# Attention with the positional products formed apart from the scores, and a reordered head loop

**Profiler page.** One profiled execution on the slowest core, in us unless ns is written; L12 is line 12 of the kernel. 1 busy time (PEld: TensorE's weight loads), 2 busy tenths in 40 slices (PEclk: granted clock), 3 DMA queues, 4 the chain that ended last, 5 costly groups with the idle time before them and its releaser, 6 DMA issues.

```text
span 223.5 us, 4353 instructions
## 1 busy us (share of the span) xinstructions
PE 205.6 (92%) x1538; PEld 158.1 (71%) x1543; DVE 158.9 (71%) x364; ACT 132.4 (59%) x233; POOL 78.3 (35%) x75
## 2 busy tenths in 40 slices
PE   7998999998657999999999999999999889789993
PEld 2456676776557888778888888888888566379973
DVE  4378473688898589968777777777786867894323
ACT  5167657878557587676767676767662332554520
POOL 0006980025246011962535353535342303470000
PEclk9999999999999999999999999999999999999998
DMA  6999405948670000043323332320200000000003
GB/s 177 339 344 299 187 0 123 209 97 161 128 235 0 3 0 0 16 182 74 115 71 121 80 108 76 112 90 5 92 3 0 0 4 0 0 3 0 0 3 94
DMA packets 28066, 19.84 MB, mean 89 GB/s; under 512 B 23696, under 2 KB 25040, under 8 KB 27920
## 3 DMA queue, kind: packets, MB, share of 16 engines
q1 hardware_dynamic: 28048, 19.61, 30.8%
HBM read 15.90 MB, written 3.70 MB: 88 GB/s over the span
## 4 chain that ended last, share of the span: by engine, by line
PE 73%; DVE 13%; DMA 4%; ACT 4%; issue 3%; POOL 1%; SPq 1%; DVEq 0%
PE banks L611 17%; PE banks L613 16%; PE banks L612 16%; PE banks L625 4%; PE banks L963 3%; PE banks L721 3%; PE banks L635 2%; DMA rel_sb<-rel_dram 2%; PE banks L619 2%; PE banks L985 2%; PE banks L772 2%; PE banks L865 1%; DMA comb_dram<-comb_t 1%; DVE stats L1260 1%; DVE onehot L1343 1%
## 5 line engine op out<-in xcount | busy, mean ns | idle before, releaser
L504 ACT ACTIVATE banks<-banks,b 128x512 f32<-128x512 f32 x64 | 40.3, 662 | 17.0 <-PE banks L613 14.7
L1186 DVE TENSOR_TENSOR hid_lo<-banks,hid_hi 128x512 fp32r<-128x512 f32 x64 | 40.9, 679 | 0.0
L1195 DVE CAST hid_hi<-banks 128x512 fp32r<-128x512 f32 x32 | 21.9, 684 | 14.7 <-ACT banks L504 14.7
L319 POOL TENSOR_TENSOR w_lo<-raw,w_hi 128x1024 fp32r<-128x1024 f32 x8 | 19.2, 2402 | 25.1 <-ACT w_hi L515 24.2
L337 POOL TENSOR_TENSOR acc<-acc,scaled 128x512 f32<-128x512 f32 x15 | 19.5, 1297 | 18.9 <-DVE scaled L1235 18.8
L611 PE MATMUL banks<-xt_hi,w_hi 128*128 128x512 f32 x64 | 25.7, 401 | 0.0
L611 PE MATMUL banks<-hid_hi,w_hi 128*128 128x512 f32 x64 | 25.4, 397 | 0.2 <-DVE scaled L1235 0.2
L613 PE MATMUL banks<-xt_hi,w_lo 128*128 128x512 f32 x64 | 25.5, 398 | 0.0
L613 PE MATMUL banks<-hid_hi,w_lo 128*128 128x512 f32 x64 | 25.3, 396 | 0.0
L612 PE MATMUL banks<-hid_lo,w_hi 128*128 128x512 f32 x64 | 25.3, 395 | 0.0
L612 PE MATMUL banks<-xt_lo,w_hi 128*128 128x512 f32 x64 | 25.3, 395 | 0.0
(11 more groups left out here) (204 smaller groups left out, 425.2 us busy)
## 6 DMA issues: line engine op xcount, KB each, us to landing
raw<-moe SPq DMA_DIRECT2D x8, 512.0 KB, 4.9
comb_bc<-comb_dram SPq DMA_DIRECT2D x8, 512.0 KB, 4.4
m<-moe SPq DMA_DIRECT2D x1, 2060.0 KB, 8.7
rel_dram<-pos_sb SPq DMA_DIRECT2D x8, 256.0 KB, 3.1
rel_sb<-rel_dram SPq DMA_DIRECT2D x16, 128.0 KB, 3.5
x_in<-x_cols SPq DMA_DIRECT2D x2, 512.0 KB, 6.3
rel_dram<-pads SPq DMA_DIRECT2D x4, 256.0 KB, 6.9
qw<-qkv_w SPq DMA_DIRECT2D x1, 768.0 KB, 8.5
```

Of the source, the lines that this page charges most:

```text
L319: pool.tensor_tensor(w_lo[j][:], raw[j][:], w_hi[j][:].bitcast(F32), ALU.subtract)\
L504: act.activation(bank[ft][:], bank[ft][:], ACT.Silu, bias=b1[j][:, ft:ft + 1]).then_inc(S["silu"], 1)
L1186: dve.tensor_tensor(hid_lo[:, c, ft], bank[ft][:], hid_hi[:, c, ft].bitcast(F32), ALU.subtract)\
L1195: dve.tensor_copy(hid_hi[:, c, 2 * pair + 1], bank[2 * pair + 1][:]).then_inc(S["h_hi"], 1)
```

**Old kernel.**

| | us |
|---|---|
| median of 3 runs | 224.78 (224.04 to 224.88) |
| the profiled execution | 225.37 |
| its span in the trace | 223.5 |
| PE busy | 205.6 (92%) |
| DVE busy | 158.9 (71%) |
| ACT busy | 132.4 (59%) |
| POOL busy | 78.3 (35%) |

**Task.**

```python
proj = jnp.einsum('bsx,xAnh->Abnsh', x, qkv)
q, k, v = (proj[0], proj[1], proj[2])
q = q + q_bias[:, None, :]
a = jnp.einsum('bnqh,bnkh->bnqk', q, k) * scale
emb = jnp.einsum('sf,fnh->nsh', sins, positional)
pos_scores = jnp.einsum('bnqh,nvh->bnqv', q, emb) * scale
a = a + relative_causal_reshape(pos_scores)
a = a + mask
a = jax.nn.softmax(a, axis=-1)
o = jnp.einsum('bnqk,bnkh->bqnh', a, v)
o = o.reshape(b, s, HEADS * HEAD_SIZE)
return o @ out_w + out_b
```

**Change tried.** Positions and scores of a tile become separate runs of 64-column matmuls, into a PSUM bank each. Each run is in two halves, one for each image; the second half waits for the first, and other work of TensorE stands between them. The positions of tiles 0 and 1 come behind the query projections and the first key projection; the other projections, positions and scores are interleaved, and all of them, tile 7's too, precede the head loop. Each of ScalarE's copies is split accordingly and reordered among the others, and value and query copies move between VectorE and ScalarE (four of eight value copies on each). On VectorE the softmax steps of a tile are interleaved with those of its neighbours, and the residual additions come later in its order. In the head loop the output projection of the last tile comes ahead of the first `up`; the transposes of the normalized second half come ahead of the router, whose filler matmuls go from four to two. The order of the write and read back of positions, GpSimd's first pieces and the layout of the attention's buffers change too. The core of the diff:

```diff
-def qkv_bank(n):
-    return (0, 1, 2, 3, 5, 6)[n % 6] if n < 12 else 4 + n % 4
+Q_BANK = ((0, 1, 2, 3), (2, 3, 5, 6))
+K_BANK = ((5, 6, 0, 1), (0, 1, 3, 5))
+V_BANK = (6, 0, 6, 0, 3, 5, 6, 0)
+POS_BANK = (7, 4, 7, 4, 4, 2, 1, 7)
+QK_BANK = (3, 5, 1, 7, 7, 4, 2, 1)
+XT1_BANK = 2
+Q_FULL = ((1, 2, 3, 4), (11, 12, 13, 14))
+K_FULL = ((5, 6, 7, 8), (15, 16, 17, 18))
+V_FULL = (9, 10, 19, 20, 21, 22, 23, 24)
...
+            def copy_pos(t):
+                act.wait_ge(S["pos_full"], t + 1)
...
-                act.activation(pos_sb[:, t % NREL].rearrange("p (b n) c -> p b n c", b=2), both[:, :, :, 1], ACT.Copy)\
+                act.activation(pos_sb[:, t % NREL].rearrange("p h c -> p (h c)"), bank[POS_BANK[t]][:], ACT.Copy)\
                     .then_inc(S["pos_ready"], 1)
...
-                act.activation(score[:, t % NS].rearrange("p n b j -> p b n j"), both[:, :, :, 0], ACT.Copy)\
+            def copy_qk(t):
+                act.wait_ge(S["scores_full"], t + 1)
+                act.activation(score[:, t].rearrange("p n b j -> p (n b j)"), bank[QK_BANK[t]][:], ACT.Copy)\
                     .then_inc(S["qk_ready"], 1)
...
+            first_weights(0)
+            act.wait_ge(S["in_small"], 16)
+            for np_ in range(NP):
+                copy_q(0, np_)
+            copy_pos(0)
+            copy_pos(1)
+            first_weights(1)
+            act.activation(wg_hi[:], sml[:, WG0:WG0 + E0], ACT.Copy).then_inc(S["gate_w_hi"], 1)
+            turned_hi(1, XT1_BANK, slice(HALF, TOK))
+            copy_qk(0)
+            copy_pos(2)
+            copy_qk(1)
+            copy_pos(3)
+            copy_qk(2)
+            copy_q(1, 2)
+            copy_q(1, 3)
+            copy_qk(3)
...
+            copy_qk(7)
+            copy_v(6)
+            copy_v(7)
...
+                if t == 6:
+                    exps(7)
                 if t >= 1:
                     act.wait_ge(S["heads_full"], t)
                     if t >= 4:
...
                         act.activation(heads_t[:, (t - 1) % 3, :, b2 * L:(b2 + 1) * L],
                                        bank[5 + b2][:, 0:NP * L].rearrange("p (n i) -> p n i", n=NP), ACT.Copy)\
                             .then_inc(S["heads_t"], 1)
-            def silus(e, c, j):
+                if t in (1, 2):
+                    exps(t + 3)
+                if t == 4:
+                    exps(6)
+            turned_hi(2, 2, slice(0, HALF))
+            act.activation(spare[:, 2:3], mhalf[:, 0:1], ACT.Silu).then_inc(S["table"], 1)
...
+            def heads_of(t, half, to_bank, keys, ready, what):
+                if half:
+                    pe.wait_ge(S["half_full"], firsts[what, t])
+                for np_ in range(NP):
+                    if not half:
+                        ready(t // TH, np_)
+                    img, h = 2 * t + half, 2 * np_ + half
+                    for n2 in range(2):
+                        rows, to = slice(n2 * HD, (n2 + 1) * HD), (n2 ^ half) * L
+                        last = mm(bank[to_bank][to:to + L, h * L:(h + 1) * L], q_sb[rows, np_, img],
+                                  k_emb[rows, np_, keys(img)], start=True, stop=True)
+                if half:
+                    last.then_inc(S[what], 1)
                 else:
...
+                    firsts[what, t] = len(firsts) + 1
+                    last.then_inc(S["half_full"], 1)
+            def positions(t, half):
+                heads_of(t, half, POS_BANK[t], lambda img: B, q_copied, "pos_full")
+            def scores(t, half):
+                heads_of(t, half, QK_BANK[t], lambda img: img, k_copied, "scores_full")
             keep_busy(6, 7)
             turn(0, 0, 7, xn)
             keep_busy(6, 0)
-            project(0)
+            pe.wait_ge(S["xt_lo"], 1)
+            pe.wait_ge(S["qkv_w_lo"], 1)
+            for np_ in range(NP):
+                project_q(0, np_)
+            pe.wait_ge(S["qkv_w_lo"], 2)
+            pe.wait_ge(S["h_ready"], 1)
+            pe.wait_ge(S["ln_out"], TH)
+            project_k(0, 0)
             pe.wait_ge(S["emb_ready"], 1)
-            turn(0, 1, 4, xn)
-            scores(2)
-            project(1)
+            positions(0, 0)
+            positions(1, 0)
+            positions(0, 1)
+            positions(1, 1)
+            pe.wait_ge(S["h_ready"], 2)
+            pe.wait_ge(S["ln_out"], 2 * TH)
+            project_k(0, 1)
+            project_k(0, 2)
+            project_k(0, 3)
+            turn(0, 1, XT1_BANK, xn)
+            scores(0, 0)
+            pe.wait_ge(S["pos_ready"], 1)
+            positions(2, 0)
+            scores(0, 1)
+            positions(2, 1)
+            scores(1, 0)
+            pe.wait_ge(S["pos_ready"], 2)
+            positions(3, 0)
+            scores(1, 1)
+            positions(3, 1)
+            pe.wait_ge(S["qkv_w_lo"], 3)
+            project_v(0)
+            scores(2, 0)
+            project_v(1)
+            scores(2, 1)
...
+            project_v(2)
+            pe.wait_ge(S["qk_ready"], 4)
+            scores(4, 0)
+            project_v(3)
+            scores(4, 1)
+            pe.wait_ge(S["pos_ready"], 5)
+            scores(5, 0)
...
+            pe.wait_ge(S["pos_ready"], 7)
+            scores(7, 0)
+            pe.wait_ge(S["v_ready"], 3)
+            project_v(6)
+            scores(7, 1)
+            pe.wait_ge(S["v_ready"], 4)
+            project_v(7)
...
+            def mix_heads(t):
+                pe.wait_ge(S["heads_t"], 2 * (t + 1))
+                if t == 0:
+                    pe.wait_ge(S["pos_ready"], NT)
+                else:
+                    pe.wait_ge(S["h1_ready"], t)
+                for np_ in range(NP):
+                    last = mm(bank[7][:, 0:X], heads_t[:, t % 3, np_], sml[:, WO + np_ * X:WO + (np_ + 1) * X],
+                              start=np_ == 0, stop=np_ == NP - 1)
+                last.then_inc(S["mixed_full"], 1)
+            for t in range(NT + 2):
                 if 1 <= t <= NT:
                     pe.wait_ge(S["normed"], t)
...
                     for np_ in range(NP):
                         last = pe.transpose(bank[4][:, np_ * P:(np_ + 1) * P],
                                             score[:, (t - 1) % NS, np_].rearrange("p b j -> p (b j)"), ident)
                     last.then_inc(S["probs_turned"], 1)
-                if t == 2:
-                    scores(7)
-                if 3 <= t:
-                    pe.wait_ge(S["heads_t"], 2 * (t - 2))
-                    if t == 3:
-                        wait_item(23)
-                    else:
-                        pe.wait_ge(S["h1_ready"], t - 3)
-                    for np_ in range(NP):
-                        last = mm(bank[7][:, 0:X], heads_t[:, (t - 3) % 3, np_], sml[:, WO + np_ * X:WO + (np_ + 1) * X],
-                                  start=np_ == 0, stop=np_ == NP - 1)
-                    last.then_inc(S["mixed_full"], 1)
-                if t == NT:
-                    pe.wait_ge(S["qk_ready"], NT)
-                    turn(1, 0, 2, xn)
+                if t >= 2:
+                    mix_heads(t - 2)
+                if t == NT + 1:
+                    pe.wait_ge(S["xt_lo"], 3)
+                    up(0, 0, 0, first=True, parts=(0,))
                 if 1 <= t <= NT:
                     pe.wait_ge(S["probs_t"], t)
-                    if t > TH:
-                        pe.wait_ge(S["v_ready_act"], 2)
-                    pe.wait_ge(S["v_ready"], 4 if t <= TH else 6)
+                    if t <= TH:
+                        pe.wait_ge(S["v_ready"], 4)
+                    else:
+                        pe.wait_ge(S["v_ready_act"], 4)
...
                     for np_ in range(NP):
...
                                           v_sb[keys, t - 1, h * HD:(h + 1) * HD],
                                           probs_t[keys, (t - 1) % 2, np_, of:of + L], start=True, stop=True)
                     last.then_inc(S["heads_full"], 1)
+                if t == NT:
+                    pe.wait_ge(S["qk_ready"], NT)
+                    turn(1, 0, 2, xn)
...
+            turn_h1(0)
+            pe.wait_ge(S["h1_ready"], NT)
+            turn(1, 1, 7, xn)
             pe.wait_ge(S["gate_w_lo"], 1)
             for t in range(NT):
                 if t == TH:
-                    turn_h1(0)
-                    pe.wait_ge(S["h1_ready"], NT)
-                    turn(1, 1, 7, xn)
                     turn_h1(1)
                     pe.wait_ge(S["ones_made"], 1)
                     mm(bank[4][:, NT * E0:NT * E0 + E1], ones[:], sml[:, WG1:WG1 + E1], start=True, stop=True)\
                         .then_inc(S["gate_mean_full"], 1)
                     pe.wait_ge(S["h_lo"], 1)
-                    keep_busy(4, 0)
+                    keep_busy(2, 0)
...
-                dve.tensor_tensor(score[:, t % NS], score[:, t % NS], rel_sb[:, t % NREL].rearrange("p (b n) j -> p n b j", b=2),
```

(175 more changed lines are left out.)

149 lines of the change are left out of this document (60 added, 89 removed).

**Effect.** New time over old: 1.0368, so slower.

The changed kernel took 233.16 us (median of 4 runs, 231.76 to 233.82), beside 224.83 us for the kernel before: the ratio is 1.0368, 95% interval 1.0313 to 1.0423, so 8.3 us slower. The prediction was 222.9 us.

The account below looks back on a forecast made before the run. VectorE was taken to pace the middle of the head loop. Loop start 4.8 us later, loop 6.0 us shorter, so last heads 1.2 us earlier; fewer fillers 0.7: 1.9 us less, 222.9 us, range 219.3 to 226.3.

Parts of the forecast that it names:

- 17.7 us forecast: Head loop, first transposes to last heads: 16.9 us for eight steps plus 0.8 for exponentials between ScalarE's copies, against 23.7 before.
- 4.8 us more forecast: Ahead of the head loop: products 2.8 us more, tile 7's products 1.0, alternations 1.0; loop start 55.3 instead of 50.5.
- the forecast gain of 0.7 us: Behind the last heads: two fewer fillers of 0.43 us each give about 0.7 us.
- VectorE sets the pace of the loop before: Middle of the head loop, 60 to 66 us: VectorE busy 5.86 of 6.00 us, TensorE 3.04; softmax work moves into the projections.
- the step that failed first: Head loop: all eight steps near 2.11 us, what TensorE and ScalarE need for one tile; 16.9 us in all.
- The round trip of positions: Ahead of the head loop: the change sends positions out earlier; no cost was put on their queue.
- The price of the products: Ahead of the loop: a tile's products as two 64-column runs take 1.38 us instead of 1.02, 2.8 more for eight tiles.
- seven more alternations: Ahead of the loop: some seven more switches between 64-row and 128-row work, estimated at 0.15 us each, 1.0 us.
- tile 7's 1.0: Tile 7's products, once inside the head loop, now precede it and add 1.0 us there.
- The strongest way to the other side: TensorE in order: sixteen second halves and many bank waits stall 0.3 us each, 4.8 us, giving 227.7; chance of slower 0.26.

**Why the prediction was wrong.**

The prediction was 222.9 us; the kernel takes 233.16, against 224.83 before. The main cause of the slowdown is that TensorE's stretch ahead of the head loop, projections and small products, grew from 26.14 to 35.10 us, 8.96 us; TensorE is busy in 35.00 of the 35.10 us. The loop behind it, which was to pay for this, didn't get shorter: from the start of the first transposes to the start of the last heads 22.97 us before, 23.87 after. Of the 10.3 us between forecast and measurement, 6.9 lie in the loop (17.7 us forecast to the end of the last heads, 24.6 measured) and 4.2 in the stretch (4.8 us more forecast, 8.96 measured); behind the loop the forecast gain of 0.7 us came to 0.9.

- **VectorE sets the pace of the loop before, and the change relieves it.** This part held: over the whole loop VectorE is busy 15.49 of 24.56 us after, 20.46 of 23.66 before.
- **So all eight steps were to run at 2.11 us, the fastest step of the loop before (the step that failed first).** The 2.11 us belonged to an order in which a tile's output projection stood two tiles behind. The change projects the tile whose heads have just been formed. With the queue order of before put back into the changed kernel, five steps took 2.56 us each: TensorE waits for the copy of the heads, and from the transposes to the projection passes 0.84 us instead of 0.50 (0.19 us of it idle, by the profile). The last two took 3.69 us, since VectorE's residual additions stand ahead of the last reciprocals and wait for TensorE. Relieving the engine that set the pace uncovered a ring of three engines: the loop took 22.3 us in that run, 4.6 us more than forecast. An attempt to undo both waits by reordering the loop closed another ring (235.1 us), so what the loop could reach stays open.
- **The round trip of positions was taken as early and free.** The change issues each write behind the read of its predecessor, and from tile 4 on the round trips follow one another at 5.1 us: tile 7's positions were copied by 57.2 us, written from 61.67 and added at 70.90. In the changed kernel the chain of waits that ended last runs through this queue from 46 to 71 us. The kernel before with this queue order alone took 231.4 us (229.6 to 234.2). Yet with the old order put back into the changed kernel the loop took 22.3 us instead of 24.6 and the time was 232.75 us, no clear gain: the chain then runs through TensorE's stretch and the loop's own ring, and a fall of TensorE's clock behind the router took back 1.6 us in the profiled execution.
- **The price of the products (the term that was mis-sized).** I took 1.38 us a tile from the heads, 64 columns in 0.69 us, and 1.0 us for seven more alternations. The runs of products take 15.3 us after (from the first matmul of each run to the next projection), 1.9 us a tile, against 7.2 us for seven tiles before (without 0.5 us in which a projection waited for VectorE): 8.1 of the 8.96 us, where the forecast had 3.8 for the same two terms (2.8, where eight times 0.36 is 2.9, and tile 7's 1.0). The other 0.9 us is near the 1.0 put down for the alternations. The heads keep all four 64x64 blocks of the array at work; the change's products don't. A half run, one image into one bank, uses two. In the kernel before, the split into 64 columns with images alternating left the time at 225.0 us; with one image after the other, the same split took 229.4. The order of images alone, with the matmuls of 128 columns, took 227.6. So twice as many matmuls of half the columns are free, and working through one image at a time costs 4.6 us there. Alternating images also alternates banks, and no run separates blocks from banks; but a bank is not limited to one matmul at a time, as one image's matmuls already take half the time per column (0.029 us for 64) of whole-array ones (0.12 us for 128), and alternating doubles the rate again. The Trainium skill, "TensorEngine Tiling (Array Packing)", under Key Properties, has different tiles of the array load weights and multiply in parallel; the trace agrees, with 37 matmuls at work in 0.35 us when images alternate, against 18 when they don't.
- **The strongest way to the other side was named with the wrong mechanism.** I priced stalls of the second halves at 0.3 us each, which no run shows, and left the 227.7 us that this gave outside the range. Added to the split in the kernel before, the waits changed nothing (229.7 against 229.4 us), as other work stands in between, and the profile of the changed kernel lists no wait of TensorE in the stretch. The Trainium skill, same page, Gotcha 1, says that different row tiles can't access the same PSUM bank at once; in this width the trace does not agree, since the two matmuls of a half run work on both row halves of the array, write the two halves of one bank's partitions, and ran side by side at the pace just given. Both images of a bank write the same partitions, and no run tries them there without the wait. What costs is the order, one image at a time, and not the wait.
- **The way back was not shown.** In the changed kernel with the old queue order, nine pairs of opposite half runs issued together gave 233.0 us, no gain: a pair fell from 0.97 to 0.69 us, but TensorE then waited for copies and for first halves. That one image at a time costs 4.6 us is shown in the kernel before; that the same price fills the longer stretch is read from the trace after; what it would give back there is open.

**What to carry to other kernels.**

Matmuls that use a 64x64 block of the array should alternate over all four blocks within a run, in two banks as here: with one image after the other the same matmuls ran at half the rate (18 matmuls at work in 0.35 us instead of 37). The changed kernel, whose bank layout asks for this order, paid 1.9 us a tile instead of 1.0. When the busiest engine of a loop is relieved, look for the ring that comes next (who waits for whose copy, and what stands ahead in each engine's order) before taking the fastest step seen as the new pace. When a producer moves earlier, look at the queue that carries its data too: in the kernel before, starting each transfer only behind the read back of the one before cost 5 us or more.

**What the runs showed of the hardware that was not expected.**

Matmuls of 64 columns on four blocks cost no more in all than half as many of 128 columns: 2.11 us for 128 records, against 2.05 us for 64 in the kernel before. Pauses of the weight loads that are put down to "issue" ahead of a run of 64-row products came 13 times, 4.5 us in all, after, and 7 times, 2.2 us, before; the matmuls overlap most of them, as a run's first matmul starts 0.33 us behind the last projection's instead of 0.23. The granted clock fell in some profiled executions where it had not before. In the changed kernel with the old queue order, behind the router's 8-column matmuls and two fillers instead of four, one shows 1.2 GHz from 92 to 94 us; the second line is the changed kernel itself, with the same two fillers:

```profile
92.00:94.00 2.00, 2.00 (x6) 1.61 (x5) 1.76 (x8) 0.66 (x1) 0.00 (x0) 0.50 0.03 8
```

```profile
92.00:94.00 2.00, 2.00 (x15) 1.83 (x15) 1.93 (x6) 1.79 (x2) 0.00 (x0) 1.00 0.04 8
```

So the fillers as the cause are not shown, and whether four would have kept the clock was not tried. In the kernel before with 64-column matmuls and alternating images the clock fell in the head loop instead (0.50 from 64 to 68 us), and the time stayed at 225.0 us.
